# The last unit of an int8 feed-forward pass: row sums closed in turn, two bias adds moved to GpSimd

## The chip, the core and the metric

One core of a Trainium2 chip runs the whole kernel. The metric is the device time of one execution in microseconds; the figure for a kernel is the median of its runs.

## What is computed

The input is `x` (8 sequences of 512 rows, 512 wide) and a context of the same shape. A layer-norm of `x` gives the queries of a banded cross attention with 16 heads, whose result is added to `x`. Then comes a feed-forward part with quantised numbers:

```python
x = x + xattn(layernorm(x), ctx, ...)
xq, s_in = quant_uint8(layernorm(x))            # one scale over the whole tensor
h  = relu(xq @ wq1.T + b1q)                     # 2048 hidden columns
hq, s_h  = quant_uint8(h)                       # scale: the maximum over the whole tensor
y  = hq @ wq2.T + b2q                           # back to 512 columns
return x + y
```

Both scales are maxima over everything, so the feed-forward part falls into two passes: the hidden values of all 8 sequences are computed first and only then can they be quantised and multiplied by the second matrix.

## The kernel before

The program is written by hand, one instruction stream for each engine, with semaphores between them. `B = 8` units (a sequence each), `TT = 4` row tiles of 128 rows in each, `FT = 16` parts of 128 hidden columns. The attention takes the time to about 675 us, the first product (line 878) that from 687 to 811, and the second pass that from 815 to the end.

The second pass goes over the units `k = 0..7`. For each part `f` of a unit:

- ScalarE (line 1089) scales a 128x512 tile of hidden values to uint8 (`h8`);
- VectorE casts it to bf16 (line 1442, `hidden(k, f)`) into `hq`, a ring of `HQ = 8` tiles, and signals `hq_ready`;
- TensorE (lines 902 to 907) waits for that part and issues four matmuls, one for each row tile `t`, into four PSUM banks `sum_bank(k, t)`: the part's 128 columns are the contraction and `w2T[:, f, :]` the moving operand. All four banks of a unit are therefore complete only with its last part. Two sets of four banks alternate.

The rows of a finished unit are made by VectorE in three steps for each row tile, all of 128x512 f32: `add_b2(k, t)` (line 1453) adds the bias row to the residual rows `x1_res`, in place, which SyncE has loaded (line 526); `scaled(k, t)` (line 1449) multiplies the sum bank by the row of scales into `y_out`; `row_out(k, t)` (line 1459) adds the two. SyncE then stores the tile (lines 537 to 540).

For the units 0 to 6 these twelve instructions are put between the casts of the unit that follows. For the last unit there is no such cover: after its sixteen casts VectorE runs four `add_b2`, then `scaled` and `row_out` of tiles 0, 1, 2 and 3. Each `scaled` waits for `hq_used`, which counts finished parts, so tile 0 waits for the same matmul as tile 3.

GpSimd has elementwise work in the attention stage: the normalising of the probabilities (line 630), half of the band's masking (line 621; the other half is VectorE's line 1215), and the addition of a bias row to residual rows (line 593). After it come two reductions over the partitions (lines 662 and 664), the last at 813 us. Two more names that the rows use: line 1247 is VectorE's rounding of `w1` to int8, from SBUF to SBUF, in the attention stage; line 1233 is a small scale of `w2`.

Of the kernel before, what the change touches and what calls it, by code (L numbers as in the profile page):

```python
# [24 lines left out]
ALU = mybir.AluOpType  # L25
# [40 lines left out]
def build(nc, x, ctx_in, wq, bq, wk, bk, wv, bv, wo, bo, w1, b1, w2, b2, out):  # L66
    B, S, D = x.shape
# [4 lines left out]
    TT = S // P  # L72
    FT = F // P
# [77 lines left out]
    def number(kinds, b, use):  # L151

        return len([1 for _, (kind, _) in ring_uses[:ring_number[b, use]] if kind[0] in kinds])

    BEFORE_GROUPS = count(before_loop, GROUPS)
    BEFORE_OTHERS = count(before_loop, OTHERS)
    ALL_OTHERS = len([1 for _, (kind, _) in ring_uses if kind[0] in OTHERS])

    def ring_place(b, use):
# [3 lines left out]
    with ExitStack() as stack:  # L163
        def sem(name):
            return stack.enter_context(nc.semaphore(name))


        start = (nc.sbuf_base + 31) // 32 * 32
        at = [start]

        def sb(name, shape, dt, where=None):
            size = (math.prod(shape[1:]) * BYTES[dt] + 31) // 32 * 32
            here = at[0] if where is None else where
            if where is None:
                at[0] += size
            return nc.alloc_sbuf_tensor_at(name, shape, dt, offset=here)
# [63 lines left out]
        w2T = sb("w2T", [P, FT, D], BF16, WT_at["q"])  # L240
# [20 lines left out]
        b2_row = sb("b2_row", [P, D], F32)  # L261
# [26 lines left out]
        HQ = 8  # L288
        xqT = sb("xqT", [P, KT, 2 * S], BF16, xqT_at)
        hq = sb("hq", [P, HQ, S], BF16, xqT_at)  # L290
# [11 lines left out]
        x1_res = sb("x1_res", [P, 2, TT, D], F32, spare_at)  # L302
# [20 lines left out]
        def sum_bank(k, t):  # L323

            return banks[:, k % 2 * TT + t, :]

        W2_PARTS, W2_AHEAD = KT * FT // 4, 4

# [45 lines left out]
        x1_res_in = [[sem(f"x1_res_in{i}_{t}") for t in range(TT)] for i in range(2)]  # L376
# [19 lines left out]
        hq_ready = sem("hq_ready")  # L396
        hq_used = sem("hq_used")
        scaled_ready = sem("scaled_ready")
        res2_ready = sem("res2_ready")
        y_ready = sem("y_ready")  # L400
        y_stored = [sem(f"y_stored{t}") for t in range(TT)]

# [162 lines left out]
        def _(pool):  # L565
# [97 lines left out]
            pool.wait_ge(hmax_ready, 1)  # L663
            pool.partition_all_reduce(g_hall, g_hmax, P, bass.bass_isa.ReduceOp.max).then_inc(hmax_all, 1)  # L664


        @block.tensor
        def _(pe):
# [17 lines left out]
            def cut(i, n=P):  # L686
                return slice(i * n, (i + 1) * n)
# [209 lines left out]
            for k in range(B):  # L897
                if k == 1:
                    pe.wait_ge(rows_ready, D // P)
                if k >= 2:  # L900
                    pe.wait_ge(scaled_ready, (k - 1) * TT)
                for f in range(FT):
                    pe.wait_ge(hq_ready, k * FT + (f + 1))
                    for t in range(TT):
                        mm = pe.matmul(sum_bank(k, t), hq[:, (k * FT + f) % HQ, cut(t)], w2T[:, f, :],  # L905
                                       start=(f == 0), stop=(f == FT - 1))
                    mm.then_inc(hq_used, 1)


        @block.scalar  # L910
# [186 lines left out]
        def _(dve):  # L1097
# [345 lines left out]

            def scaled(k, t):

                dve.wait_ge(hq_used, k * FT + FT)
                if k > 0:
                    dve.wait_ge(y_stored[t], k * (32 if t == 0 else 16))
                dve.tensor_tensor(y_out[:, t, :], sum_bank(k, t), scale2_row[:, :], ALU.mult).then_inc(scaled_ready, 1)

            def add_b2(k, t):
                dve.wait_ge(x1_res_in[k % 2][t], k // 2 * 16 + 16)
                dve.tensor_tensor(x1_res[:, k % 2, t, :], x1_res[:, k % 2, t, :], b2_row[:, :], ALU.add
                                  ).then_inc(res2_ready, 1)

            def row_out(k, t):
                dve.wait_ge(scaled_ready, k * TT + (t + 1))
                dve.wait_ge(res2_ready, k * TT + (t + 1))
                dve.tensor_tensor(y_out[:, t, :], y_out[:, t, :], x1_res[:, k % 2, t, :], ALU.add).then_inc(y_ready, 1)

            for f in range(FT):
# [4 lines left out]
            for k in range(B - 1):  # L1466
                for f in range(FT):
                    hidden(k + 1, f)
                    if f in (4, 7, 10, 13):
                        add_b2(k, f // 3 - 1)  # L1470
                    if f in (5, 8, 11, 14):
                        scaled(k, f // 3 - 1)
                    if f in (6, 9, 12, 15):
                        row_out(k, f // 3 - 2)
            for t in range(TT):
                add_b2(B - 1, t)
            for t in range(TT):
                scaled(B - 1, t)
                row_out(B - 1, t)
# [21 lines left out]
```

## Time and profile before

| | us |
|---|---|
| median of 3 runs | 943.74 |
| lowest and highest | 941.42, 944.02 |
| the profiled execution, its own time | 942.28 |
| its span, first to last instruction | 940.6 |
| TensorE busy in the span | 865.1 (92%) |
| VectorE busy | 736.6 (78%) |
| ScalarE busy | 556.5 (59%) |
| GpSimd busy | 423.7 (45%) |

The profile is one execution. Start times count from the span's start. PE is TensorE's matmuls, DVE is VectorE, ACT ScalarE, POOL GpSimd, SP SyncE; a "q" behind a name is that engine's instruction queue, so SPq shows the issuing of transfers and DVEq a wait that stands in VectorE's queue by itself. A merged row has its count behind an x and its time from the start of the first to the end of the last. Neighbouring VectorE instructions overlap a little: one of 0.685 us follows another after 0.60 us. The line numbers are those of the kernel before.

### The profile page before, as it was taken

To read this page: it belongs to the slowest core of one execution; us is meant where nothing else is said; L and a number is where in the kernel's file an instruction comes from. 1 tells how busy PE (TensorE), PEld (TensorE's weight loads), DVE (VectorE), ACT (ScalarE), POOL (GpSimd) and SP (SyncE) were. 2 spreads that over 40 slices of the span, in tenths; PEclk is the share of its full clock that TensorE was granted. 3 is DMA by queue.
4 is the path that set the end of the run, shared out by engine and by line. 5 is a ranking of instruction groups with operands and counts; after the bars stand their busy time and mean duration, and the time that the engine had idled before them with its cause. 6 is when DMAs were issued, how large, how long until landed. Compare 5 with 4: busy or idle time off the path is not lost.

```text
span 940.6 us, 19306 instructions
## 1 busy us (share of the span) xinstructions
PE 865.1 (92%) x6700; PEld 583.1 (62%) x6724; DVE 736.6 (78%) x2245; ACT 556.5 (59%) x1695; POOL 423.7 (45%) x491
## 2 busy tenths in 40 slices
PE   3798999999999999999999999977789999889996
PEld 2576777777777777777777777745545444334442
DVE  3557787878778888887878888875668888799997
ACT  2346565665665656756666666655567433379983
POOL 1125865865875677577586577654400000000000
PEclk9899999999999999999999999987879999999998
DMA  9500030130221221022032030025256765759972
GB/s 295 174 1 2 1 139 32 57 136 24 69 91 69 68 81 67 34 92 91 24 113 91 24 113 2 12 82 222 57 168 235 243 229 207 268 174 356 365 255 97
DMA packets 49040, 114.24 MB, mean 121 GB/s; under 512 B 7600, under 2 KB 7600, under 8 KB 47920
## 3 DMA queue, kind: packets, MB, share of 16 engines
q1 hardware_dynamic: 48944, 113.01, 34.9%
q8 instruction: 54, 0.88, 0.4%
q14 instruction: 42, 0.34, 0.1%
HBM read 77.87 MB, written 35.13 MB: 120 GB/s over the span
## 4 chain that ended last, share of the span: by engine, by line
PE 46%; issue 25%; DVE 22%; ACT 6%; POOL 1%; POOLq 0%; DVEq 0%; ACTq 0%
PE banks L677 20%; PE banks L905 10%; PE banks L776 4%; PE banks L765 4%; PE banks L795 4%; ACT probs L948 4%; DVE neg_max L1206 3%; DVE banks L1193 3%; DVE pT L1215 3%; PE banks L717 2%; DVE banks L1201 2%; DVE res_stats L1180 1%; DVE stats L1135 1%; DVE w L1247 1%; DVE am L1240 1%
## 5 line engine op out<-in xcount | busy, mean ns | idle before, releaser
L621 POOL TENSOR_TENSOR pT<-pT,sides_T 128x512 f32<-128x512 f32 x128 | 165.7, 1294 | 133.8 <-ACT pT L958 132.5
L948 ACT ACTIVATE probs<-banks,neg_max 128x128 f32<-128x128 f32 x512 | 181.7, 372 | 36.6 <-DVE neg_max L1206 34.0
L630 POOL TENSOR_TENSOR probs<-probs,recip 128x512 f32<-128x512 f32 x128 | 134.4, 1060 | 83.6 <-DVE recip L1211 83.0
L1193 DVE COPY_PREDICATED banks<-below,banks 128x256 f32<-128x256 int32 x256 | 96.5, 423 | 76.0 <-issue 75.6
L958 ACT COPY pT<-banks 128x512 f32<-128x512 f32 x128 | 75.2, 588 | 115.5 <-PE banks L776 115.5
L905 PE MATMUL banks<-w2T,hq 128*128 128x512 bf16 x502 | 112.4, 383 | 8.4 <-DVE hq L1442 7.9
L878 PE MATMUL banks<-xqT,w1T 128*128 128x512 bf16 x498 | 118.0, 385 | 1.7 <-DVE xqT L1360 1.0
L948 ACT ACTIVATION_READ_ACCUMULATOR probs<-banks,neg_max 128x1 f32 x512 | 107.5, 210 | 0.0
L795 PE MATMUL banks<-pT,v 128*32 128x128 f32 x2048 | 85.7, 285 | 22.9 <-DVE pT L1215 22.8
L1206 DVE TENSOR_REDUCE neg_max<-banks 128x2 f32<-128x256 f32 x256 | 95.8, 417 | 0.0
L905 PEld LDWEIGHTS banks<-w2T,hq 128*128 128x128 bf16 x512 | 50.0, 98 | 70.5 <-issue 6.3
L1215 DVE TENSOR_TENSOR pT<-banks,sides_T 128x512 f32<-128x512 f32 x128 | 87.3, 682 | 5.0 <-ACT pT L958 4.6
L795 PEld LDWEIGHTS banks<-pT,v 128*32 128x32 f32 x2048 | 49.2, 110 | 65.5 <-issue 41.0
L776 PE MATMUL banks<-ident,probs 128*128 128x128 f32 x512 | 86.2, 292 | 0.1
L878 PEld LDWEIGHTS banks<-xqT,w1T 128*128 128x128 bf16 x512 | 48.6, 99 | 53.5 <-issue 3.6
L765 PE MATMUL banks<-k_group,q_group 32*128 32x256 f32 x1024 | 76.2, 413 | 4.1 <-ACT q_group L937 3.3
L776 PEld LDWEIGHTS banks<-ident,probs 128*128 128x128 f32 x512 | 55.1, 143 | 35.9 <-issue 27.0
L913 ACT ACTIVATE aT_hi<-banks 128x128 fp32r<-128x128 f32 x128 | 35.7, 279 | 54.5 <-PE banks L795 54.1
L1386 DVE CUSTOM_DVE_ANT_0 ring<-banks,zero 128x512 f32<-128x512 f32 x80 | 55.3, 692 | 12.4 <-PE banks L878 12.1
L765 PEld LDWEIGHTS banks<-k_group,q_group 32*128 32x128 f32 x1024 | 47.8, 190 | 20.5 <-issue 10.9
L664 POOL PARTITION_ALL_REDUCE sc<-sc x1 | 0.4, 352 | 131.5 <-DVE sc L1421 131.5
L677 PE MATMUL banks<-xT_hi,WqT_hi 128*128 128x512 f32 x128 | 53.7, 420 | 1.6 <-DVE xT_lo L1114 1.5
(162 smaller groups left out, 1895.4 us busy)
## 6 DMA issues: line engine op xcount, KB each, us to landing
h_groups<-ring SPq DMA_DIRECT2D x14, 768.0 KB, 3.8
c_nat<-in_ctx SPq DMA_DIRECT2D x8, 1024.0 KB, 7.6
x_rows<-res SPq DMA_DIRECT2D x32, 256.0 KB, 2.0
x_in<-x_rows SPq DMA_DIRECT2D x32, 256.0 KB, 4.0
x_res<-x_rows SPq DMA_DIRECT2D x32, 256.0 KB, 4.7
h_groups<-ring SPq DMA_DIRECT2D x14, 512.0 KB, 2.9
x_nat<-in_x SPq DMA_DIRECT2D x8, 768.0 KB, 5.5
res<-in_x SPq DMA_DIRECT2D x24, 256.0 KB, 3.4
```

The lines of the kernel that those rows point to most:

```text
L621: pool.tensor_tensor(pT[:, 2, :].rearrange("p (h q) -> p h q", h=HG), pT[:, 0, :].rearrange("p (h q) -> p h q", h=HG), sides_T[:, 1, :].un ...
L630: pool.tensor_tensor(probs[:, r, :, :], probs[:, r, :, :], recip[:, r, :].unsqueeze(2).to_broadcast([P, HG, P]), ALU.mult).then_inc(probs_ ...
L677: mm = pe.matmul(bank, a, c, start=(n == 0), stop=(n == 3 * len(steps) - 1))
L765: mm = pe.matmul(o, q_group[rows, c % 2, cut(j + n)], k, start=True, stop=True, tile_position=(h * DK, 0))
L776: tr = pe.transpose(turn_bank[:, cut(h)], probs[:, u % 4, h, :], ident[:, :])
L795: mm = pe.matmul(value_bank[h * DK:(h + 1) * DK, :], vN[:, parity, t, first:first + DK], pT[:, 1 + i, cut(h)], start=(i == 0), stop=(i == ...
L878: mm = pe.matmul(banks[:, f % 4, :], w1T[:, k, cut(f)], xqT[:, k, cut(n % 2, S)], start=(k == 0), stop=(k == KT - 1))
L905: mm = pe.matmul(sum_bank(k, t), hq[:, (k * FT + f) % HQ, cut(t)], w2T[:, f, :], start=(f == 0), stop=(f == FT - 1))
L948: last = act.activation(probs[:, r, h, :], score_bank[h][:, n * 2 * P:n * 2 * P + P], ACT.Exp, scale=-1.0, bias=neg_max[:, r, h:h + 1], ac ...
L1193: last = dve.copy_predicated(four[:, :, 0, :], below[:, :].bitcast(I32).unsqueeze(1).to_broadcast([P, 2, P]), four[:, :, 1, :])
L1206: dve.tensor_reduce(neg_max[:, r:r + 2, h], four[:, :, 0, :], AX.X, ALU.min).then_inc(max_ready, 1)
L1215: dve.tensor_tensor(pT[:, 1, :].rearrange("p (h q) -> p h q", h=HG), turn_bank.rearrange("p (h q) -> p h q", h=HG), sides_T[:, 0, :].unsqu ...
```

## The change

For the last unit, TensorE goes over parts 0 to 10 as before, four tiles for each part. The last five parts are taken tile by tile: parts 11 to 15 of tile 0, then of tile 1, 2 and 3, and after each tile a new semaphore `sums_closed` counts up. The `scaled` of the last unit waits for its own tile's count.

Of the four `add_b2` of the last unit, tiles 2 and 3 are done by GpSimd, which waits for the last cast (`hq_ready` at 128) and for the load of the residual rows, and signals `last_res_ready`; the `row_out` of those two tiles wait for that. The two adds of tiles 0 and 1 stay where they were on VectorE.

```diff
@@ gpsimd, after the second reduction over partitions
+            pool.wait_ge(hq_ready, B * FT)
+            for t in (2, 3):
+                pool.wait_ge(x1_res_in[(B - 1) % 2][t], (B - 1) // 2 * 16 + 16)
+                pool.tensor_tensor(x1_res[:, (B - 1) % 2, t, :], x1_res[:, (B - 1) % 2, t, :], b2_row[:, :], ALU.add
+                                   ).then_inc(last_res_ready, 1)
@@ tensor, second product
-                for f in range(FT):
+                for f in range(FT if k < B - 1 else FT - LAST_TILES):
                     pe.wait_ge(hq_ready, k * FT + (f + 1))
                     for t in range(TT):
                         mm = pe.matmul(sum_bank(k, t), hq[:, (k * FT + f) % HQ, cut(t)], w2T[:, f, :],
                                        start=(f == 0), stop=(f == FT - 1))
                     mm.then_inc(hq_used, 1)
+
+            for t in range(TT):
+                for f in range(FT - LAST_TILES, FT):
+                    if t == 0:
+                        pe.wait_ge(hq_ready, (B - 1) * FT + (f + 1))
+                    mm = pe.matmul(sum_bank(B - 1, t), hq[:, ((B - 1) * FT + f) % HQ, cut(t)], w2T[:, f, :],
+                                   start=False, stop=(f == FT - 1))
+                mm.then_inc(sums_closed, 1)
@@ vector, scaled
-                dve.wait_ge(hq_used, k * FT + FT)
+                if k < B - 1:
+                    dve.wait_ge(hq_used, k * FT + FT)
+                else:
+                    dve.wait_ge(sums_closed, t + 1)
@@ vector, row_out
-                dve.wait_ge(res2_ready, k * TT + (t + 1))
+                if k == B - 1 and t >= 2:
+                    dve.wait_ge(last_res_ready, t - 1)
+                else:
+                    dve.wait_ge(res2_ready, k * TT + (t + 1))
@@ vector, the last unit
-            for t in range(TT):
+            for t in range(2):
                 add_b2(B - 1, t)
             for t in range(TT):
                 scaled(B - 1, t)
                 row_out(B - 1, t)
```

`LAST_TILES` is 5.

## Rows read from the trace of the kernel before

**Rows 1.** The page: span, and the granted TensorE clock in 40 slices.

```profile
span 940.6 us, 19306 instructions
...
PEclk9899999999999999999999999987879999999998
```

**Rows 2.** Stretches at the end: us, busy (count) of PE, PEld, DVE, ACT, POOL; PEclk; DMA share; GB/s.

```profile
928.80:931.30 2.50, 2.50 (x13) 1.16 (x12) 2.49 (x5) 0.00 (x0) 0.00 (x0) 1.00 0.27 105
931.30:932.65 1.35, 1.31 (x7) 0.39 (x4) 0.00 (x0) 0.00 (x0) 0.00 (x0) 1.00 0.00 0
932.65:938.10 5.45, 0.00 (x0) 0.00 (x0) 5.26 (x8) 0.00 (x0) 0.00 (x0) 0.72 0.44 132
938.10:940.60 2.50, 0.00 (x0) 0.00 (x0) 0.00 (x0) 0.00 (x0) 0.00 (x0) 0.50 0.34 131
```

**Rows 3.** The page's groups of the two products: busy, mean ns, idle before.

```profile
L905 PE MATMUL banks<-w2T,hq 128*128 128x512 bf16 x502 | 112.4, 383 | 8.4 <-DVE hq L1442 7.9
L878 PE MATMUL banks<-xqT,w1T 128*128 128x512 bf16 x498 | 118.0, 385 | 1.7 <-DVE xqT L1360 1.0
```

**Rows 4.** The chain that ended last: start us, us, what.

```profile
914.53 10.74 PE banks L905 x49
...
925.33 7.30 PE banks L905 x33
...
933.49 0.02 DVEq L1458
```

**Rows 5.** VectorE's timeline at the end: start us, us, line, out<-in, count, idle before.

```profile
926.93 0.42 DVE L1442 CAST hq<-h 128x512 bf16<-128x512 uint8 x1
...
927.87 0.42 DVE L1442 CAST hq<-h 128x512 bf16<-128x512 uint8 x1
928.20 0.68 DVE L1459 TENSOR_TENSOR y_out<-y_out,x_res 128x512 f32<-128x512 f32 x1
928.80 2.49 DVE L1453 TENSOR_TENSOR x_res<-x_res,b_row 128x512 f32<-128x512 f32 x4
932.65 0.69 DVE L1449 TENSOR_TENSOR y_out<-banks,scale_row 128x512 f32<-128x512 f32 x1 [1.36 <-PE banks L905]
933.38 0.69 DVE L1459 TENSOR_TENSOR y_out<-y_out,x_res 128x512 f32<-128x512 f32 x1
933.98 0.68 DVE L1449 TENSOR_TENSOR y_out<-banks,scale_row 128x512 f32<-128x512 f32 x1
...
937.36 0.69 DVE L1459 TENSOR_TENSOR y_out<-y_out,x_res 128x512 f32<-128x512 f32 x1
```

**Rows 6.** SyncE's last load of residual rows; such loads from 906 to 918: us to landing.

```profile
915.48 0.44 SPq L526 DMA_DIRECT2D x_res<-x_rows  x1
...
x_res<-x_rows SPq DMA_DIRECT2D x4, 256.0 KB, 2.7
```

**Rows 7.** One line's instructions each: duration ns least/median/most, first and last start.

```profile
L593 POOL TENSOR_TENSOR res<-res,bo_row x32: 1262/1283/1457, 119.8 to 671.0; 128x512 f32<-128x512 f32 x32
...
L630 POOL TENSOR_TENSOR probs<-probs,recip x128: 1032/1042/1227, 50.1 to 665.1; 128x512 f32<-128x512 f32 x128
...
L1247 DVE TENSOR_SCALAR w<-w_nat,inv_w x16: 435/837/1598, 354.3 to 616.1; 128x512 int8<-128x512 f32 x16
...
L1215 DVE TENSOR_TENSOR pT<-banks,sides_T x128: 675/681/693, 59.0 to 669.7; 128x512 f32<-128x512 f32 x128
```

**Rows 8.** Timeline of VectorE and of GpSimd at 359 us, and of GpSimd at 528.

```profile
359.52 0.88 DVE L1233 TENSOR_SCALAR s_w<-am 128x4 f32<-128x4 f32 x1
...
359.09 1.28 POOL L593 TENSOR_TENSOR res<-res,bo_row 128x512 f32<-128x512 f32 x1
...
527.96 2.22 POOL L630 TENSOR_TENSOR probs<-probs,recip 128x512 f32<-128x512 f32 x2 [0.79 <-DVE recip L1211]
```

**Rows 9.** GpSimd's timeline: its first masks, and its last instruction.

```profile
12.94 0.28 POOL L570 TENSOR_SCALAR_AFFINE_SELECT ident<-ident 128x128 f32<-128x128 f32 x1 [11.92 <-issue]
...
813.21 0.35 POOL L664 PARTITION_ALL_REDUCE sc<-sc  x1 [131.50 <-DVE sc L1421]
```

More of the change, by code:

```diff
@@ L325, in sum_bank @@
             return banks[:, k % 2 * TT + t, :]
+        LAST_TILES = 5
         W2_PARTS, W2_AHEAD = KT * FT // 4, 4
@@ L399, in build @@
         res2_ready = sem("res2_ready")
+        sums_closed = sem("sums_closed")
+        last_res_ready = sem("last_res_ready")
         y_ready = sem("y_ready")
```

## The prediction

> **What bounds the kernel now.** I read the page first: the kernel spans 940.6 us and TensorE's granted clock is full (2.4 GHz) over the second pass but for the last slice, in which TensorE has stopped [rows 1]. Then the table of stretches around the end [rows 2]: TensorE is busy without a gap up to 932.63 us, VectorE has work until 931.3, is idle for 1.35 us, and then works alone for 5.4 us; 2.5 us more pass until the last store has landed. The chain of waits says the same in order of time [rows 4]: TensorE's second product, then multiply and add of row tile 0, of tile 1, 2 and 3, each on VectorE. So until 932.63 TensorE sets the time, and behind it a serial tail of 5.4 us on VectorE and one store. Only that end can move: whatever TensorE does before it is unchanged in number and length.
>
> How the tail is built is in VectorE's timeline [rows 5]. A tile takes two instructions of 0.69 us, `scaled` (sum bank times scale row) and `row_out` (plus the residual row). From one `scaled` to the next is 933.98 - 932.65 = 1.33 us, so four tiles take 4 x 1.33 = 5.3, and from the first `scaled` to the end of the last `row_out` it is 937.36 + 0.69 - 932.65 = 5.40 us. Ahead of the tail stand four `add_b2` in 2.49 us, which is a pitch of (2.49 - 0.68) / 3 = 0.60 us, and then the idle 1.36 us for the last matmul.
>
> **Part 1, the sums closed in turn.** No matmul is added or removed. In the second-last piece of the chain 49 matmuls take 10.74 us [rows 4]; without the 0.38 us of the last of them [rows 3] that is 10.36 / 48 = 0.216 us from one to the next. A unit of 64 takes 13.8 us, and in the order of before all four banks close in the last 0.65 us. In the new order the last 20 matmuls are five for tile 0, five for tile 1, and so on. If TensorE doesn't stall, tile 3 still closes at 932.63, tile 2 at 932.63 - 5 x 0.216 = 931.55, tile 1 at 930.47 and tile 0 at 929.39.
>
> Does TensorE stall? It now wants part 15 of `hq` for tile 0 at about 932.63 - 0.38 - 15 x 0.216 = 929.0, where before it wanted it at 931.6. The last cast starts at 927.87 and takes 0.42, so part 15 is there at 928.29 [rows 5]: 0.7 us early. Parts 11 to 14 come 0.94 us apart before it and are wanted 0.22 us apart from 928.15 on, so they are there too. I cost the new order at nothing; this cover of 0.7 us hides it, and if it were gone each 0.1 us of lateness moves the close of tile 0 by as much, which has 0.6 us of slack of its own (below). That the last 20 matmuls have no `hq_used` signal costs nothing, since no cast is left that waits for it.
>
> **Part 2, two bias adds leave VectorE.** After `row_out` of the unit before (928.20) VectorE runs two `add_b2` instead of four: 928.80 + 2 x 0.60 = 930.01. By then tile 0 is closed (929.39), so the first `scaled` starts at 930.01 instead of 932.65. The next ones want their banks at 931.34, 932.67 and 934.00, and they close at 930.47, 931.55 and 932.63: VectorE is never made to wait by TensorE again. With nothing else in the way the tail starts 932.65 - 930.01 = 2.64 us earlier, and the end with it. The stores keep their pitch of 1.33 us and the last one its 2.5 us. The buffer of `y_out` tile 3, stored for the unit before from about 928.9 on, is wanted at 934.00: no wait. This 2.64 us is the most that the change can give; of it 1.36 us is idle time (closing early) and 1.2 us the two adds, and each part alone would give only 1.36 or, for the adds without early closing, nothing.
>
> **Part 3, the two adds on GpSimd.** They start when the last cast is done, 928.35. The same shape there takes 1.28 us [rows 7], so alone they would be done at 929.6 and 930.9; `row_out` of tiles 2 and 3 wants them at 930.01 + 2.66 + 0.73 = 933.4 and 934.7. They are 3.8 us early. Their rows are loaded in time: the load of tile 3 is issued at 915.48 and that of tile 2 2.8 us before it, and such a load lands 2.7 us later [rows 6]. No queue other than GpSimd's own holds anything behind them, and its queue is empty after 813.6 [rows 9].
>
> **But what do they do to VectorE beside them?** Here is the real unknown. VectorE's rounding of w1, a one-input instruction from SBUF into SBUF, takes 0.435 us at best, 0.837 in the median and 1.598 at worst in the attention stage [rows 7]; a tiny one of 4 columns took 0.88 us, from 359.52 to 360.40, and the GpSimd add beside it ended at 359.09 + 1.28 = 360.37 [rows 8]. It stood until GpSimd was done. The masking of `pT` (L1215), one input from PSUM and one from SBUF, runs beside GpSimd's other half of the same masking and is 0.675 to 0.693 in all 128 [rows 7]: not held. `scaled` is like the second (PSUM and SBUF). `add_b2` and `row_out` have both inputs in SBUF, and the trace has no such large instruction beside a busy GpSimd. Bounds: nothing, as the masking, up to the whole 1.28 us for each add on GpSimd, as the rounding. I take it that they are held, since they read and write SBUF alone as the held ones do.
>
> The Trainium skill (SBUF — State Buffer, section "SBUF: two separate sides") says the same of this very kind: VectorE with two SBUF inputs and GpSimd reading SBUF take an exclusive lock, and the second fully blocks. By that rule the hold is certain; by the masking rows alone it would be nothing and the gain 2.64.
>
> What the hold costs: GpSimd asks at 928.35, during `row_out` (6,3), gets in at about 928.85 and ends at 930.1; `add_b2` 0 starts then, 1.28 us late. For the second add there are two orders. GpSimd gets in again before `add_b2` 1: another 1.28, `scaled` of tile 0 starts at 930.01 + 2.56 = 932.57 and 0.1 us is gained. At 527.96 two GpSimd operations took 2.22 [rows 8] where 2.08 (2 x 1.04) is usual [rows 7], with the waiting VectorE instruction let through between them: they alternate, which is this order. Or it gets in beside `scaled` of tile 0, which isn't held: then `row_out` alone is late by 1.28 - 0.60 = 0.7, 2.0 in all, and 0.7 us is gained. If both fall beside a `scaled`, 2 x 0.65 = 1.3 is lost and 1.3 gained. I take 0.4 us, between the first two.
>
> **The sum.** The profiled execution took 942.28 us, of which 940.6 is the span. 942.28 - 0.4 = 941.9. It was 0.7 us under the middle of the four times shown (941.42, 942.28, 943.74, 944.02: 943.0), so I forecast 942.6 us.
>
> **Rivals.**
> Full gain (0.30): `add_b2` and `row_out` run beside GpSimd unhindered, as the masking does. Gain 2.64 us or 0.28%: 939.6 in the profiled execution's terms, 940.4 in the median's. For it: the instructions have the masking's length and form. Against: all held ones were SBUF to SBUF.
>
> The sums don't close early or it doesn't matter (0.09): the five matmuls in a row into one bank, or a late part of `hq`, hold TensorE. The first product writes four in a row into one bank at the same 0.38 us each [rows 3], so I doubt it. It would need 0.6 us at tile 0 to be seen at all; the gain then shrinks towards 0: 943.0.
>
> Slower (0.08): GpSimd can't start its adds at 928.35. Its first operation after the opening memsets was preceded by 11.92 us in which it waited for nothing shown [rows 9], and between its last elementwise operation and now it has run another kind, the reduction over partitions. If it needs such a stretch again and it comes behind the wait for the last cast, the adds run from 940.3 to 942.8, the last `row_out` ends at 943.5 instead of 938.05, and the kernel takes 942.28 + 5.5 = 947.8. It decides from 937.36 - 928.35 - 2.56 = 6.45 us of delay on. If the stretch comes ahead of the wait for the cast, once the load of tile 2 has landed (915.4), it ends at 927.3 and costs nothing. That is the likelier: the chain shows that of two waits in front of one instruction the one written second stands alone in the queue (DVEq L1458) [rows 4], here that of the load, and the first rides on the instruction itself.
> The Trainium skill (GPSIMD Engine Reference, section "Instruction dispatch") gives approximately 6 us for the first call of a freshly loaded kernel; behind the wait that would just stay hidden.
>
> **Chances.** Held by GpSimd: 0.53, and then the time is within 0.3% (2.8 us, about what a measurement of this kernel can tell from no change). Full gain, 0.30: with 2.64 us just inside that bound, a measurement puts it outside in about half. Not closing early 0.09, within. Slower 0.08. So faster 0.16, same 0.76, slower 0.08. The range reaches from the full gain with the spread of the runs (940.4 - 1.0) to no gain at the upper run (944.0 + 0.6): 939.4 to 944.6; the late start of GpSimd is left out.
>
> **What would show it.** In the profile after: first `scaled` of the last unit at 930.0 (full gain) or 931.9 to 932.6 (held), its wait on TensorE gone; an `add_b2` or `row_out` of 1.3 to 2 us instead of 0.685 beside a GpSimd add of more than 1.28; the adds on GpSimd at 928.4; TensorE's last matmul still 5.4 us before the old end; the last four tiles 1.33 us apart. I am wrong if GpSimd's adds start after 934, if TensorE's last 20 matmuls have gaps, or if no VectorE instruction is longer and the tail still is not 2.6 us earlier.

## The result

The changed kernel takes 934.63 us (median of 4 runs, 933.33 to 934.79) against 942.96 us before (4 runs, 941.42 to 944.02); the ratio is 0.9919, with a 95% interval of 0.9901 to 0.9936. The forecast was 942.6 with a range down to 939.4, and a gain of more than 0.3% had a chance of 0.16. It was wrong, and not by the size of a term in the tail: three quarters of the gain lie at the other end of the kernel.

| us from the span's start, profiled executions | before | after |
|---|---|---|
| first mask on GpSimd | 12.94 | 1.51 |
| first cast of the second pass | 815.24 | 809.48 |
| last cast | 927.87 | 922.12 |
| first `scaled` of the last unit | 932.65 | 924.26 |
| end of the last `row_out` | 938.05 | 930.35 |
| end of the span | 940.6 | 932.9 |

Between the first and the last cast nothing has changed (112.6 us in both). 5.76 us are gained ahead of the first cast, 1.9 us behind the last. Together 7.7, and 942.28 - 7.65 = 934.63, the profiled execution's own time.

**The start.** GpSimd's timeline of the kernel after (start us, us, instruction, idle time before it):

```profile
0.82 0.20 POOL L573 MEMSET ident<- 128x128 f32 x1
1.51 0.29 POOL L575 TENSOR_SCALAR_AFFINE_SELECT ident<-ident 128x128 f32<-128x128 f32 x1 [0.49 <-POOL ident L573]
...
807.45 0.35 POOL L669 PARTITION_ALL_REDUCE sc<-sc  x1 [131.47 <-DVE sc L1440]
922.63 4.52 POOL L674 TENSOR_TENSOR x_res<-x_res,b_row 128x512 f32<-128x512 f32 x2 [114.83 <-DVE hq L1461]
```

The first mask had 11.92 us of unexplained idle time ahead of it [rows 9]; now it has 0.49. TensorE's first transposes need the identity that this operation makes. In the kernel after they no longer wait for it but for the first weights, as the chain of waits at the start shows (start us, us, what):

```profile
0.78 5.59 DMA w_nat_k<-in_L_xattn_Wk
...
6.51 3.65 PE banks L719 x16
...
22.86 3.66 PE banks L728 x16
```

They begin at 6.51 where before it was 13.64: 7.1 us earlier. Some of it is given back. The transposes of `x` take 3.66 us here, and this stretch ran at a granted clock of 0.50, which is the lower of its two levels (1.2 GHz):

```profile
22.80:26.60 3.80, 3.65 (x16) 3.27 (x16) 2.95 (x6) 1.85 (x4) 0.00 (x0) 0.50 0.62 192
```

In the kernel before the same sixteen took 2.71 us, with a mean granted clock of 0.71:

```profile
29.37 2.71 PE banks L717 x16
...
29.30:32.10 2.80, 2.69 (x16) 2.25 (x16) 2.73 (x6) 1.69 (x4) 0.00 (x0) 0.71 0.00 0
```

That is 0.95 of the 7.1 - 5.8 = 1.3 us; the rest is made of smaller differences that were not followed up.

What else is new on GpSimd is shown by the instructions of the line of its two adds (duration ns least/median/most, first and last start):

```profile
L674 POOLq MODIFY_POOL_CONFIG  x2: 83/83/83, 807.8 to 807.8; - x2
L674 POOL TENSOR_TENSOR x_res<-x_res,b_row x2: 1712/2277/2842, 922.6 to 925.4; 128x512 f32<-128x512 f32 x2
```

Right behind the last reduction GpSimd's queue gives an order twice, MODIFY_POOL_CONFIG, that it did not give at this place before. In the kernel before the same order stands in two places, ahead of the first mask (1.2 us) and ahead of the first reduction (672.5 us), where the kind of work on GpSimd changes; the third line is the order ahead of the first mask in the kernel after:

```profile
L570 POOLq MODIFY_POOL_CONFIG  x2: 11/11/11, 1.2 to 1.3; - x2
...
L662 POOLq MODIFY_POOL_CONFIG  x2: 13/13/13, 672.5 to 672.5; - x2
...
L575 POOLq MODIFY_POOL_CONFIG  x2: 11/11/11, 1.4 to 1.4; - x2
```

So the kernel after still gives the order at its start. What has changed is what follows: the mask starts 0.1 us behind the order, where before it was 11.7 us.

The Trainium skill (GPSIMD Engine Reference, section "Instruction dispatch") says what the order is: it can load new code for GpSimd while the kernel runs. The experiments below ask whether that is what shortens the start.

**The tail.** VectorE's timeline of the kernel after, from the last cast on:

```profile
922.12 0.42 DVE L1461 CAST hq<-h 128x512 bf16<-128x512 uint8 x1
922.45 0.69 DVE L1484 TENSOR_TENSOR y_out<-y_out,x_res 128x512 f32<-128x512 f32 x1
923.05 1.29 DVE L1475 TENSOR_TENSOR x_res<-x_res,b_row 128x512 f32<-128x512 f32 x2
924.26 0.69 DVE L1471 TENSOR_TENSOR y_out<-banks,scale_row 128x512 f32<-128x512 f32 x1
924.98 1.04 DVE L1484 TENSOR_TENSOR y_out<-y_out,x_res 128x512 f32<-128x512 f32 x1
925.95 0.68 DVE L1471 TENSOR_TENSOR y_out<-banks,scale_row 128x512 f32<-128x512 f32 x1
926.66 1.04 DVE L1484 TENSOR_TENSOR y_out<-y_out,x_res 128x512 f32<-128x512 f32 x1
927.62 0.68 DVE L1471 TENSOR_TENSOR y_out<-banks,scale_row 128x512 f32<-128x512 f32 x1
928.34 0.69 DVE L1484 TENSOR_TENSOR y_out<-y_out,x_res 128x512 f32<-128x512 f32 x1
...
929.66 0.69 DVE L1484 TENSOR_TENSOR y_out<-y_out,x_res 128x512 f32<-128x512 f32 x1
```

The first `scaled` starts 924.26 - 922.12 = 2.14 us behind the last cast; the forecast without a hold was 930.01 - 927.87 = 2.14 [rows 5]. Its wait for TensorE is gone. Two `row_out` take 1.04 instead of 0.69 us: 0.35 us each, 0.70 in all. So the tail's gain is 2.64 - 0.70 = 1.94.

### The profile page after: what moved, and what is told of

It reads as the page before. It is cut to its first block, busy times and chain, and to the rows that moved or that the text cites. A ratio compares the mean times of both kernels' runs of the same rounds, so it can differ in the third digit from the quotient of the medians.

```text
span 932.9 us, 19309 instructions
## 1 busy us (share of the span) xinstructions
PE 866.2 (93%) x6700; PEld 584.5 (63%) x6724; DVE 736.3 (79%) x2243; ACT 556.7 (60%) x1695; POOL 428.2 (46%) x493
## 4 chain that ended last, share of the span: by engine, by line
PE 58%; DVE 23%; issue 10%; ACT 6%; POOL 1%; DMA 1%; DVEq 0%; ACTq 0%
PE banks L688 20%; PE banks L889 12%; PE banks L916 9%; PE banks L787 5%; PE banks L776 4%; PE banks L806 4%; ACT probs L967 4%; DVE neg_max L1225 3%; DVE banks L1212 3%; DVE pT L1234 3%; PE banks L728 3%; DVE banks L1220 2%; DVE res_stats L1199 1%; PE banks L813 1%; DVE stats L1154 1%
## 5 line engine op out<-in xcount | busy, mean ns | idle before, releaser
L916 PE MATMUL banks<-w2T,hq 128*128 128x512 bf16 x482 | 108.0, 383 | 8.4 <-DVE hq L1461 7.9
L916 PEld LDWEIGHTS banks<-w2T,hq 128*128 128x128 bf16 x492 | 48.1, 99 | 68.1 <-issue 6.1
L776 PEld LDWEIGHTS banks<-k_group,q_group 32*128 32x128 f32 x1024 | 47.8, 190 | 20.5 <-issue 10.9
L674 POOL TENSOR_TENSOR x_res<-x_res,b_row 128x512 f32<-128x512 f32 x2 | 4.5, 2277 | 114.8 <-DVE hq L1461 114.8
```

The source lines that it names most:

```text
L776: mm = pe.matmul(o, q_group[rows, c % 2, cut(j + n)], k, start=True, stop=True, tile_position=(h * DK, 0))
```

## Experiments: the start

One theory: the start depends on the code that GpSimd used last, and what is loaded survives from one execution to the next. In the kernel before this is the reduction's, so every execution begins by fetching the elementwise code; the adds at the end leave that one in place. The rival: something else in the changed kernel shortens it. Each experiment was timed beside the kernel before on the same chip; its ratio is to that.

**A tiny elementwise operation behind the last reduction.** The expectations call this experiment e1.

```diff
             pool.partition_all_reduce(g_hall, g_hmax, P, bass.bass_isa.ReduceOp.max).then_inc(hmax_all, 1)
+            own.link(pool, pool.tensor_tensor(three_halves[:, :], three_halves[:, :], three_halves[:, :], ALU.mult))
```

> The kernel before, with one tiny elementwise operation on GpSimd (128x4, a table that nobody reads any more) right behind its last reduction over partitions; the tail is untouched. Theory (code residency): GpSimd's elementwise code is loaded again at 807 to 813 us in nobody's way and is still there when the next execution begins, so the 11.9 us ahead of its first mask shrink to about 0.5, TensorE's first transposes start some 7 us earlier, and 5.7 us are gained: about 937.3 against 943.0, ratio 0.994; the tail from the first scaled on stays 1.33 us a tile from the last matmul on. Rival (the start's gain has to do with the changed tail, its new semaphores or chance): no change, 943.0, with the 11.9 us still there.

Measured: 934.98 us, ratio 0.9917 (0.9888 to 0.9947). One operation of 0.19 us on 4 columns, whose result nobody reads, gives the ratio of the whole change, though part of it is not its own (below). GpSimd's timeline of this kernel:

```profile
1.51 0.29 POOL L570 TENSOR_SCALAR_AFFINE_SELECT ident<-ident 128x128 f32<-128x128 f32 x1 [0.49 <-POOL ident L568]
...
805.85 0.35 POOL L664 PARTITION_ALL_REDUCE sc<-sc  x1 [131.50 <-DVE sc L1422]
816.01 0.19 POOL L665 TENSOR_TENSOR three_halves<-three_halves 128x4 f32<-128x4 f32 x1 [9.81 <-issue]
```

The idle time of the start has moved to 806 us, where nobody waits for GpSimd. The tail is that of the kernel before: 12.7 us from the last cast to the end of the span in both. The span's gain is larger than the 5.7 us forecast (933.2 against 940.6, first cast at 807.87). The start alone gives about what was forecast: GpSimd's bias add that came at 596.90 us before (line 593) comes at 591.39, 5.5 us earlier. The rest, 1.9 us, is gained between 620 and 665 us, where TensorE's granted clock is higher in this execution. The two stretches before (us; busy of PE, PEld, DVE, ACT, POOL; the number after these is the clock):

```profile
620.00:640.00 20.00, 15.97 (x132) 11.04 (x134) 12.47 (x44) 10.37 (x44) 9.18 (x8) 0.74 0.40 133
640.00:665.00 25.00, 19.21 (x177) 12.89 (x170) 13.35 (x45) 12.84 (x53) 13.82 (x12) 0.73 0.43 168
```

and the same stretches of this kernel:

```profile
620.00:640.00 20.00, 14.73 (x138) 10.31 (x136) 11.77 (x41) 10.60 (x43) 9.19 (x8) 0.83 0.44 141
640.00:665.00 25.00, 19.63 (x169) 13.54 (x169) 15.11 (x51) 10.51 (x43) 16.64 (x14) 0.80 0.44 162
```

The kernel after has 0.74 and 0.73 there, as before, and a kernel below whose start is not changed has 0.83 and 0.80. So this part comes and goes without a change at the start and is not put down to the edit. The ratio equals that of the whole change because these 1.9 us happen to be worth as much as the tail's gain.

**The same, with one more reduction behind it.**

```diff
+            own.link(pool, pool.tensor_tensor(three_halves[:, :], three_halves[:, :], three_halves[:, :], ALU.mult))
+            own.link(pool, pool.partition_all_reduce(three_halves[:, 0:1], three_halves[:, 1:2], P, bass.bass_isa.ReduceOp.max))
```

> As e1, but behind the tiny elementwise operation stands one more reduction over partitions, so that the last code that GpSimd used is the reduction's again, as in the kernel before. Theory (residency across executions): the 11.9 us ahead of the first mask are back, and the time is that of before, 943.0. Rival (a longer GpSimd queue, or a second load anywhere in the program, is what shortens the start): the start stays short as in e1, 937.3.

Measured: 942.81 us, ratio 1.0003 (0.9984 to 1.0023). The gain is gone, and the idle time is back:

```profile
11.94 0.28 POOL L570 TENSOR_SCALAR_AFFINE_SELECT ident<-ident 128x128 f32<-128x128 f32 x1 [10.92 <-issue]
...
823.23 0.19 POOL L665 TENSOR_TENSOR three_halves<-three_halves 128x4 f32<-128x4 f32 x1 [9.47 <-issue]
829.42 0.38 POOL L666 PARTITION_ALL_REDUCE three_halves<-three_halves  x1 [6.00 <-issue]
```

The two programs are the same up to the tiny operation. What differs at 1.5 us of an execution is only what the one before it left behind. That is the shortest argument that a state carries over: nothing that a program does at 829 us can otherwise delay its own start. That this state is loaded code is a reading of the order and of the waits behind it; what the runs show by themselves is that the start depends on the kind of operation that came last.

The waits also say what a change cost here: 9.5 to 11.9 us ahead of an elementwise operation, 6.0 ahead of the reduction. The Trainium skill (GPSIMD Engine Reference, section "Instruction dispatch") gives approximately 6 us for the first call of a freshly loaded kernel; the traces agree where a reduction was waited for, and show more ahead of the elementwise operations. But the kind of code isn't the only difference. These are the two stretches of this kernel (the last two numbers are the mean share of the DMA engines and GB/s):

```profile
813.80:823.20 9.40, 6.63 (x23) 2.59 (x24) 7.30 (x23) 7.27 (x11) 0.00 (x0) 0.82 0.94 315
823.70:829.40 5.70, 4.65 (x22) 1.94 (x21) 5.32 (x17) 3.84 (x6) 0.00 (x0) 1.00 0.44 148
```

All the long waits stand beside transfers that keep the DMA engines 90% busy or more, the two short ones (this one and that of the next experiment) beside 44% and 52%. Whether the elementwise code is longer to load or the transfers slow the load was not tested.

**The kernel after, with one more reduction behind the two adds.**

```diff
                 pool.tensor_tensor(x1_res[:, (B - 1) % 2, t, :], x1_res[:, (B - 1) % 2, t, :], b2_row[:, :], ALU.add
                                    ).then_inc(last_res_ready, 1)
+            own.link(pool, pool.partition_all_reduce(three_halves[:, 0:1], three_halves[:, 1:2], P, bass.bass_isa.ReduceOp.max))
```

> The kernel after with one more reduction over partitions behind GpSimd's two adds (its result is not used). Theory: the tail's gain of 1.95 us stays, the start's 5.7 us go, since the reduction's code is what is left at the end: about 941.0, or some us more if that code load, which begins only at 921 us when the wait of the adds is over, outlasts the last store. Rival: 934.6, as the kernel after.

Measured: 941.83 us, ratio 0.9991 (0.9973 to 1.0008). Everything in the change is kept and its gain is lost:

```profile
12.34 0.28 POOL L575 TENSOR_SCALAR_AFFINE_SELECT ident<-ident 128x128 f32<-128x128 f32 x1 [11.31 <-issue]
...
929.67 4.52 POOL L674 TENSOR_TENSOR x_res<-x_res,b_row 128x512 f32<-128x512 f32 x2 [114.81 <-DVE hq L1462]
940.15 0.38 POOL L676 PARTITION_ALL_REDUCE three_halves<-three_halves  x1 [5.96 <-issue]
```

The last `row_out` ends 8.23 us behind the last cast (929.16), as in the kernel after (8.23). Of the tail's gain 1.1 us don't reach the span, since the reduction ends at 940.5, 0.6 us behind the time at which the last store would have landed (937.39 + 2.5), and the program's own end comes behind it at 941.0.

**How much of the start arrives.** The same bias add of GpSimd (596.90 us in the kernel before) can be read in every trace. In the kernel after it comes 5.6 us earlier, and in the other traces with a short start, here and in the next section, between 4.5 and 7.0 us earlier; with a long start it comes 0.0 to 1.3 us later. The transposes of the start begin some 7 us earlier wherever the start is short, so what is left of that depends on what follows. TensorE's granted clock goes with it: from 14 to 95 us its mean was 0.89 in the trace with 4.5 us (the adds on GpSimd alone), 0.92 in the kernel after and 0.94 in the trace with 7.0 (no adds on GpSimd). It doesn't account for all, since two other traces with 0.94 have 5.9 and 6.2. The 5.7 us of the forecasts are one trace's figure, which other executions need not repeat to the microsecond.

## Experiments: the tail

**The sums closed in turn, all four adds on VectorE.** The kernel after without the block on GpSimd and without the wait for it in `row_out`, and with

```diff
-            for t in range(2):
+            for t in range(TT):
                 add_b2(B - 1, t)
```

> The kernel after without the adds on GpSimd: VectorE makes all four bias adds of the last unit, the sums are still closed in turn. Theory: the start is that of before (11.9 us ahead of the first mask); VectorE ends its adds at 931.3 in the time of before, all wanted banks are closed, so the first scaled starts 1.4 us earlier and no VectorE instruction is longer than 0.69 us: 941.6. Rival (the closing in turn has a hand in the start, or TensorE stalls in its last 20 matmuls): 936 for the former, 943.0 for the latter.

Measured: 939.63 us, ratio 0.9975 (0.9958 to 0.9991). In this trace the first cast comes at 812.32 instead of 815.24, although GpSimd's first mask is as late as before (12.36 us): these 2.9 us go with the granted clock, which is 0.83 from 620 to 640 us and 0.80 from 640 to 665 here, as in the first experiment. So of the measured 0.25% about the tail's 1.4 us (0.15%) are the edit's. The times of single executions agree: six of the ten had a mean clock of 0.974 and a median of 939.0 us, against 940.5 for the five of 25 executions of the kernel before that had 0.973. The tail is read against its own last cast at 924.94:

```profile
925.87 2.49 DVE L1470 TENSOR_TENSOR x_res<-x_res,b_row 128x512 f32<-128x512 f32 x4
928.28 0.68 DVE L1466 TENSOR_TENSOR y_out<-banks,scale_row 128x512 f32<-128x512 f32 x1
929.00 0.69 DVE L1476 TENSOR_TENSOR y_out<-y_out,x_res 128x512 f32<-128x512 f32 x1
```

The first `scaled` follows the four adds at once, 3.34 us behind the last cast where it was 4.78: 1.4 us gained, which is the idle 1.36 us of [rows 5], and no `row_out` is longer than 0.69. The last matmul ends 4.74 us behind the last cast, as before, so the new order costs TensorE nothing.

**The two adds on GpSimd alone.** The kernel before with the block on GpSimd, its signal and the wait for it in `row_out`:

```diff
-            for t in range(TT):
+            for t in range(2):
                 add_b2(B - 1, t)
```

> The kernel before with the two bias adds of the last unit on GpSimd and nothing else: the sums close together as before. Theory: the elementwise code stays loaded, so the start is short (0.5 us ahead of the first mask) and 5.7 us are gained there; in the tail nothing, since the first scaled waits for the last matmul as before, and GpSimd's adds are done by then: about 937, ratio 0.994, tail from the last matmul to the last row_out 5.4 us as before. Rival (the tail gives the larger part of the gain): 941 or more.

Measured: 936.49 us, ratio 0.9944 (0.9924 to 0.9964), none of it from the tail. The first mask is at 1.51 and the first cast at 808.73, 6.5 us earlier: 4.5 of that are there at the bias add of 596.90, and 2.0 come between 620 and 665 us, at the higher clock of the first experiment (0.83 and 0.80). That the time is so close to the forecast is partly luck: less than 5.7 arrived from the start, and the clock made up for it. The tail is unchanged, 12.7 us; VectorE has only exchanged work for waiting:

```profile
922.29 1.28 DVE L1460 TENSOR_TENSOR x_res<-x_res,b_row 128x512 f32<-128x512 f32 x2
926.14 0.69 DVE L1456 TENSOR_TENSOR y_out<-banks,scale_row 128x512 f32<-128x512 f32 x1 [2.56 <-PE banks L912]
```

**The kernel after without the adds of tiles 2 and 3.** These two tiles of the last unit lack the bias, and their `row_out` wait for no add; the tiny operation of the first experiment keeps the elementwise code in place.

```diff
-            pool.wait_ge(hq_ready, B * FT)
-            for t in (2, 3):
-                ...
+            own.link(pool, pool.tensor_tensor(three_halves[:, :], three_halves[:, :], three_halves[:, :], ALU.mult))
```

> The kernel after without the bias adds of tiles 2 and 3 of the last unit: these rows lack the bias, in exchange nothing runs on GpSimd beside the tail; the tiny elementwise operation of e1 keeps its code loaded. Theory (a GpSimd add beside two-input VectorE work from SBUF holds it, and is held by it): both row_out of 1.04 us fall back to 0.69, the first scaled starts at the same distance from the last cast (2.14 us), and the tail ends 0.7 us earlier than in the kernel after. Rival (no hold; the 1.04 us come from something else, such as the closing banks): they stay at 1.04 and nothing changes in the tail.

Measured: 932.46 us, ratio 0.9900 (0.9871 to 0.9928). Read against the last cast (920.69), the first `scaled` is at 2.14 us as in the kernel after, both longer `row_out` are back at 0.69, and the last one ends at 7.52 us instead of 8.23: 0.7 us, as forecast. The other 1.4 us that the profiled execution is shorter than that of the kernel after are there at the first cast already (808.05 against 809.48) and are not the edit's.

```profile
922.83 0.68 DVE L1467 TENSOR_TENSOR y_out<-banks,scale_row 128x512 f32<-128x512 f32 x1
923.54 0.69 DVE L1478 TENSOR_TENSOR y_out<-y_out,x_res 128x512 f32<-128x512 f32 x1
924.15 0.68 DVE L1467 TENSOR_TENSOR y_out<-banks,scale_row 128x512 f32<-128x512 f32 x1
924.87 0.69 DVE L1478 TENSOR_TENSOR y_out<-y_out,x_res 128x512 f32<-128x512 f32 x1
```

So the hold is real, and its price is 0.70 us. This is what the section of the Trainium skill named in the prediction (SBUF — State Buffer, "SBUF: two separate sides") says of two-input VectorE work beside GpSimd; both engines were held here, GpSimd's first add more than VectorE (2.84 us instead of 1.28).

**Two versions that go further.** In both, the adds of tiles 0 and 1 lie in VectorE's idle 1.15 us ahead of the first `scaled` of unit 6, and six parts are taken tile by tile:

```diff
-        LAST_TILES = 5
+        LAST_TILES = 6
...
+                    if k == B - 2 and f == 5:
+                        for t in range(2):
+                            add_b2(B - 1, t)
                     if f in (5, 8, 11, 14):
                         scaled(k, f // 3 - 1)
...
-            for t in range(2):
-                add_b2(B - 1, t)
```

Since `row_out` counts finished adds, those of tiles 1 to 3 of unit 6 wait for two more (not shown in the cut). In the expectations below v3 is this version.

> The kernel after with two edits: the bias adds of tiles 0 and 1 of the last unit go into VectorE's idle 1.15 us ahead of the first scaled of unit 6, and the last six parts instead of five are taken tile by tile. Theory: the first scaled of the last unit comes 1.2 us earlier, if its bank is closed then (18 matmuls before the last: 3.9 us before TensorE's end); TensorE's closes, 1.3 us apart, are then as late as VectorE. GpSimd's adds fall beside scaled and row_out and hold one or both row_out: 0.5 to 1.2 us faster than the kernel after, about 933.7. Rival: with less VectorE work ahead of the tail GpSimd's adds hold it as much as was saved: 934.6.

Measured: 930.75 us, ratio 0.9887 (0.9866 to 0.9908), the best of all here. From the last cast (919.97) to the end of the span it is 9.6 us, 1.2 less than in the kernel after; that is what the edit gives. The rest of the distance to the kernel after (first cast at 807.33 instead of 809.48) lies in stretches that the edit doesn't touch. Both `row_out` beside GpSimd are still 1.04 long:

```profile
920.30 0.68 DVE L1484 TENSOR_TENSOR y_out<-y_out,x_res 128x512 f32<-128x512 f32 x1
920.90 0.68 DVE L1471 TENSOR_TENSOR y_out<-banks,scale_row 128x512 f32<-128x512 f32 x1
921.62 1.04 DVE L1484 TENSOR_TENSOR y_out<-y_out,x_res 128x512 f32<-128x512 f32 x1
```

The second version also lets GpSimd start as soon as its rows are loaded:

```diff
-            pool.wait_ge(hq_ready, B * FT)
```

> As v3, and GpSimd's two adds wait only for their loads (landed about 6 and 4 us before the last unit's casts are done) and not for the last cast. Theory: the first add falls into time in which VectorE is ahead and costs nothing; the second falls among the casts of unit 7, of which each is held at most once, so VectorE is up to 1.3 us late from there on; the tail itself is free of holds: between 0.5 us slower and 0.7 us faster than v3. Rival (VectorE isn't held by a GpSimd operation that is itself queued behind it): 0.7 us faster than v3.

Measured: 934.31 us, ratio 0.9926 (0.9903 to 0.9949), 3.6 us more than without this edit (3.1 in the profiled executions). 1.7 is there at the first cast already (809.04 against 807.33) and not the edit's; from the first cast to the end of the span it is 123.6 against 122.2, so the edit costs 1.4 us, where I had expected at most 0.5. The tail proper is the shortest of all, 8.9 us from the last cast, with no `row_out` longer than 0.69. But the last cast comes 114.7 us behind the first instead of 112.6. GpSimd's adds start at 909.30 and 911.99, as soon as their rows are loaded: 14.5 and 11.8 us ahead of the last cast, and not the 6 and 4 of the expectation. VectorE's timeline shows who pays:

```profile
908.79 2.83 DVE L1460 CAST hq<-h 128x512 bf16<-128x512 uint8 x5
911.55 0.68 DVE L1474 TENSOR_TENSOR x_res<-x_res,b_row 128x512 f32<-128x512 f32 x1
912.15 1.48 DVE L1460 CAST hq<-h 128x512 bf16<-128x512 uint8 x1
```

Five casts took 1.76 us in this place before and one takes 0.42; they were held by 1.07 and 1.06 us. TensorE then runs out of casts in the last parts (total us, times, longest):

```profile
PEld banks L923 <- DVE hq L1460: 2.8, 4, 0.8
...
PE banks L923 <- DVE hq L1460: 1.6, 3, 0.5
```

I had counted the first add as free because VectorE was ahead. It wasn't ahead by enough: without this edit TensorE has no such waits in these parts. Whether it would have been enough with fewer than six parts taken tile by tile was not run.

## Why the prediction was wrong, step by step

**"Only that end can move."** This is the step that failed, and it cost 5.8 of the 7.7 us. I had the row in hand: 11.92 us in which GpSimd "waited for nothing shown" ahead of its first mask [rows 9], and I used it only as a possible price of the adds at the end. I did not ask what the program's first 13 us were waiting for, since no line of the diff is there, nor what the next execution finds when this one has ended with another kind of operation. The experiments leave little room: the tiny operation brings the short start, a reduction behind it takes it back, in the old kernel, and a reduction behind the adds does so in the new.

**Where the code change falls.** The rival in which it came behind the wait for the last cast was held unlikely, rightly, though not where the prediction put it: the order is given at 807.8 us, ahead even of the wait for the load, and the adds started 0.1 us after the last cast.

**The sums closed in turn.** Right: TensorE ends 4.74 us behind the last cast in both, and its last 20 matmuls have no gap (4.48 us, a pitch of 0.216). The first `scaled` was forecast at 930.01 in the time of before, and 924.26 + 5.75 = 930.01. With closing alone the gain was 1.4 us as worked out, with the adds alone nothing, also as worked out.

**The hold by GpSimd.** The mechanism was right, its size was not: I put the loss at 2.64 - 0.4 = 2.24 us, and it was 0.70. The wrong part is who gets in. I let GpSimd in behind the `row_out` that ran when it asked. The rows show the opposite: VectorE's `row_out` and both `add_b2`, one right behind the other, ran at full speed, and GpSimd's first add took 2.84 us instead of 1.28. It did its work beside the first `scaled`, which isn't held, and only the end of it was in the way of a `row_out`: 0.35 us instead of the 0.65 that I had worked out for this order of things. By its usual length it began at 922.63 + 2.84 - 1.28 = 924.19 and ended at 925.47, 0.49 us behind the start of that `row_out` (924.98). The prediction had 0.6 us from a `scaled` to its `row_out`; it is 0.72 [rows 5: 932.65, 933.38]. Why 0.35 and not 0.49 was lost is open. With the adds alone on GpSimd its two adds met the same three VectorE instructions and took 4.07 us instead of 2.56, so this order is not that of one trace alone. The rows of before had only single held VectorE instructions beside GpSimd [rows 8]; I took an order from them that doesn't hold for three in a row. Among the chained casts of the last version GpSimd did get in, after 0.76 us (2.04 instead of 1.28), so which of the two goes first depends on more than being back to back, and what decides it is open.

**The range.** It reached down to the full gain of the tail, and with a gain of 1.9 in the tail alone the time would have been 941.1, inside. All the mechanisms that I listed were in the last 13 us of the kernel.

**One reading.** The granted clock isn't full all through the second pass, as the prediction has it: from 815 to 821 us its mean is 0.72 in the trace of before, which a slice of the page hides (a 9 is 90% or more). No term of the sum used it.

## What to carry to other kernels

A program that is run again and again can begin in the state that its last operation left: where GpSimd uses two kinds of operation (elementwise and a reduction over partitions, say), end with the kind that the start needs, in a place where nobody waits, and read the first idle stretch of every engine as part of any change to the last operations. Work moved to GpSimd holds VectorE's work between SBUF and SBUF, so it is cheapest beside instructions that read PSUM, and dear beside a chain of casts that TensorE will soon wait for. Closing a group of sums in turn cost TensorE nothing as long as its parts came in time, and is worth what the consumer had been waiting for and no more.

## What the runs showed of the hardware

- Ahead of its first mask GpSimd stands idle for 0.49 us when the program ends with an elementwise operation on GpSimd, and for 10.9 to 11.9 us when it ends with a reduction over the partitions. Within a program the change took 9.5 to 9.9 us to the elementwise kind, beside busy DMA engines, and 6.0 us to the reduction, beside less busy ones.
- A two-input VectorE instruction from SBUF is held by a GpSimd operation, as the one-input rounding of before is: 0.35 us twice in the kernel after, nothing without GpSimd. The uint8 to bf16 cast is held too, by 1.07 and 1.06 us. `scaled`, which reads PSUM and SBUF, never was. GpSimd's add, in turn, was stretched from 1.28 to 2.84 us.
- Five matmuls in a row into one bank are as fast as into four banks in turn: all 20 take 379 ns, the median of before.
- TensorE's mean granted clock from 620 to 665 us was 0.73 in six of the ten traces and 0.81 in four. From the bias add of 596.90 us to the first cast it was 218.2 to 218.4 us in the six and 215.4 to 216.5 in the four. A comparison of two spans sees that as well as the edit; the distance from the last cast to the end does not.
